# Layer three of a graph network: six normalised tiles turned through HBM and VectorE, and the aggregate's first groups moved

### Which function is being tuned?

```python
h = jnp.maximum(_layernorm(x), 0.0);  x = x + _L0_gnn_ref(h, adj, ...)   # attention weighed by adj
h = jnp.maximum(_layernorm(x), 0.0);  x = x + _L1_gnn_ref(h, adj, w)     # (adj @ h) @ w
h = jnp.maximum(_layernorm(x), 0.0);  x = x + _L2_gnn_ref(h, adj, W)     # the change is here
h = jnp.maximum(_layernorm(x), 0.0);  x = x + _L3_gnn_ref(h, adj, ...)   # two hops of a learned transition

def _L2_gnn_ref(x, adj, W):                       # x is (8, 1024, 256), adj (8, 1024, 1024)
    deg = jnp.sum(adj, axis=-1, keepdims=True)
    agg = jnp.einsum('bij,bjf->bif', adj, x) / jnp.maximum(deg, 1e-06)
    return jax.nn.relu(jnp.einsum('bnf,of->bno', jnp.concatenate([x, agg], axis=2), W))
```

### Which lines change?

Tiles 2 to 7 of the third layer are no longer turned by TensorE. Each pair of normalised tiles is stored to HBM, read back in four DMAs so that each 32x32 block of the turned tile lies in its place but unturned, and one VectorE transpose turns all blocks of the pair into `ht_work`, which shares its bytes with `ht_lo`. ScalarE copies from there to `ht_hi`, and VectorE subtracts in place. In TensorE's list T2 to T7 are gone, J1 comes after P7, and F0 and F1 stand between J1 and J2. A normalisation into a slot of `h` waits for the store of what it held. The sixth adjacency load of the fourth layer is issued with the last two, after all projections.

```diff
--- before.py
+++ after.py
@@ -32,6 +32,8 @@
 LNS = 4 * NB
 TRS = 3 * NB
 TR_LAYER = {0: 0, 2: 1, 3: 2}
+TURNED = {2: (2, 4, 6)}
+TURNS = tuple((l, j) for l in TURNED for j in TURNED[l])
 STORES = ((0, 4), (4, 6), (6, 7), (7, 8))
 
 ENDS = {0: BPC, BPC: BPC + 2, BPC + 2: NB}
@@ -57,9 +59,9 @@
 FIRST_POOL = ("B0 N0 N1 N2 N3 s0 b0 b1 b2 b3 b4 b5 b6 b7")
 BLOCKS_POOL = ("N0 N1 N2 N3 N4 N5 N6 N7 W1 W2")
 THIRD_POOL = ("N0 N1 N2 N3 N4 N5 N6 N7 W3 C0 W4 K0")
-BLOCKS_PE = ("b0 b1 b2 b3 a3 d4 d5 c4 c5 d6 c6 c7 d7 f4 f5 e4 P0 P1 f6 P2 P3 e5 T0 e6 e7 f7 J0 T1 T2 P4 P5 P6 T3 P7 J1 J2 J3 T4 T5 F0 T6 F1 J4 J5 T7 F2 F3 J6 J7 F4 F5 F6 F7")
-BLOCKS_ACT = ("N4 N5 B4 N6 B5 B6 N7 B7 A0 A1 n0 H0 n1 A2 A3 n2 H1 H2 R0 n3 H3 R1 n4 R2 n5 n6 H4 R3 n7 H5 H6 H7 R4 R5 R6 R7")
-BLOCKS_DVE = ("x4 s4 x5 x6 s5 s6 x7 s7 B4 B5 B6 B7 A0 A1 X0 S0 X1 S1 X2 S2 X3 S3 H0 A2 A3 X4 H1 X5 H2 S4 S5 H3 R0 X6 X7 S6 R1 S7 R2 H4 H5 H6 R3 H7 R4 R5 R6 R7")
+BLOCKS_PE = ("b0 b1 b2 b3 a3 d4 d5 c4 c5 d6 c6 c7 d7 f4 f5 e4 P0 P1 f6 P2 P3 e5 T0 e6 e7 f7 J0 T1 P4 P5 P6 P7 J1 F0 F1 J2 J3 F2 F3 J4 J5 J6 F4 J7 F5 F6 F7")
+BLOCKS_ACT = ("N4 N5 B4 N6 B5 B6 N7 B7 A0 A1 n0 H0 n1 A2 A3 n2 n3 H1 R0 n4 R1 n5 H2 H3 R2 n6 R3 n7 H4 H5 H6 H7 R4 R5 R6 R7")
+BLOCKS_DVE = ("x4 s4 x5 x6 s5 s6 x7 s7 B4 B5 B6 B7 A0 A1 X0 S0 X1 S1 X2 S2 X3 S3 H0 A2 A3 X4 H1 X5 S4 S5 R0 X6 X7 S6 R1 S7 Z2 H2 H3 R2 R3 Z4 H4 H5 Z6 H6 H7 R4 R5 R6 R7")
 WEIGHTS_PE = ("O4 O5 T0 P6 T1 Q6 J0 J1 T2 T3 O7 J2 J3 T4 T5 G0 I0 J4 J5 T6 T7 G1 J6 J7 G2 I1 G3 G4 G5 G6 G7 V0 V1 V2 V3 V4 V5 V6 V7")
 WEIGHTS_ACT = ("N0 N1 H0 H1 N2 N3 H2 H3 R0 R1 N4 N5 R2 R3 H4 H5 N6 C0 G0 N7 R4 H6 H7 R5 R6 G1 R7 C1 G2 E0 E1 G3 W0 W1 E2 E3 E4 W2 W3 G4 E5 G5 G6 W4 W5 G7 E6 E7 W6 K0 W7 K1 K2 K3")
 WEIGHTS_DVE = ("X0 S0 X1 S1 X2 X3 S2 S3 H0 X4 H1 X5 S4 S5 X6 R0 H2 H3 S6 X7 S7 H4 H5 R1 R2 R3 H6 H7 R4 R5 R6 R7 P0 P1 W0 W1 P2 P3 W2 W3 P4 P5 W4 W5 D0 P6 P7 W6 Y0 Y1 Y2 Y3 W7")
@@ -104,6 +106,8 @@
         p_work = at("p_work", [P, RING, CH], F32, 86 * KB)
         ht_hi = at("ht_hi", [P, FB, N], F32R, 92 * KB)
         ht_lo = at("ht_lo", [P, FB, N], F32R, 100 * KB)
+        ht_work = at("ht_work", [P, FB, N], F32, 100 * KB)
+        turns = at("turns", [P, 2, FB, 2, P], F32, 68 * KB)
 
 
         wq_raw = at("wq_raw", [P, FB, D + 1], F32, 0)
@@ -164,6 +168,7 @@
         si_col = sb("si_col", [P, NB])
         si_rows = bv_row[0:BPC].rearrange("p (c n) -> p c n", c=2)
         si_d = nc.dram_tensor("si_row", (1, N), F32).ap()
+        h_d = nc.dram_tensor("h_rows", (len(TURNS), 2, P, D), F32).ap()
         esj = sb("esj", [P, NB])
         den = sb("den", [P, NB])
         esi = sb("esi", [P, NB])
@@ -205,6 +210,7 @@
         mul3_done, whi_done, wlo_done = sem("mul3_done"), sem("whi_done"), sem("wlo_done")
         r3_done, sj_done, esi_done = sem("r3_done"), sem("sj_done"), sem("esi_done")
         gh_done, g1_done, own_done = sem("gh_done"), sem("g1_done"), sem("own_done")
+        h_written, h_loaded, turn_done = sem("h_written"), sem("h_loaded"), sem("turn_done")
         ghi_done, glo_done, glo_late_done = sem("ghi_done"), sem("glo_done"), sem("glo_late_done")
 
 
@@ -231,6 +237,19 @@
         def tr_at(l, j):
 
             return TR_LAYER[l] * NB + j
+
+        def turned(l, j):
+
+            return j - j % 2 in TURNED.get(l, ())
+
+        def turn_at(l, j):
+
+            return TURNS.index((l, j - j % 2))
+
+        def tr_count(l, j):
+
+            done = [(k, i) for k in TR_LAYER for i in range(NB) if not turned(k, i)]
+            return done.index((l, j)) + 1
 
         def tr_bank(l, j):
             if l == 0:
@@ -311,11 +330,15 @@
                 sp.wait_ge(res_read, L1)
                 for s in range(NV, NV + 5):
                     load_adj(s)
-                sp.wait_ge(res_done, L1 + NB)
-                load_adj(NV + 5)
+                for l, j in TURNS:
+                    if l == 2:
+                        turn_h(l, j)
                 sp.wait_ge(pj_done, 2 * NB)
-                for s in range(NV + 6, 2 * NV):
+                for s in range(NV + 5, 2 * NV):
                     load_adj(s)
+                for l, j in TURNS:
+                    if l == 3:
+                        turn_h(l, j)
                 sp.wait_ge(setup_p, SETUP_P)
                 for c in range(2):
                     si_row(c)
@@ -330,6 +353,20 @@
                     (wk10_raw[:], halves(wk10_d)), (bk3_raw[:], bk3_d.partition_broadcast(P)),
                 ):
                     sp.dma_start(dst, src).then_inc(w_more_loaded, 16)
+
+            def turn_h(l, j):
+
+                k = turn_at(l, j)
+                slot = (l * NB + j) % HRING
+                sp.wait_ge(*h_ready(l, j + 1))
+                sp.dma_start(h_d[k].rearrange("a p d -> p a d"), h[:, slot:slot + 2]).then_inc(h_written, 16)
+                sp.wait_ge(h_written, 16 * (k + 1))
+                if k >= 2:
+                    sp.wait_ge(turn_done, k - 1)
+                for b in range(4):
+                    sp.dma_start(turns[32 * b:32 * b + 32, k % 2].rearrange("c f a (n d) -> c f a n d", d=32),
+                                 h_d[k].rearrange("a (n c) (f b d) -> b c f a n d", c=32, f=FB, b=4)[b]
+                                 ).then_inc(h_loaded, 16)
 
             def si_row(c):
 
@@ -488,14 +525,21 @@
                 if before == 1:
                     act.wait_ge(rlo_done, q - HRING)
                 elif before >= 0:
-                    act.wait_ge(tr_done, tr_at(before, k) + 1)
+                    if turned(before, k):
+                        act.wait_ge(h_written, 16 * (turn_at(before, k) + 1))
+                    else:
+                        act.wait_ge(tr_done, tr_count(before, k))
                 src = x_in if l == 0 else x
                 sc.activation(h[:, (q - 1) % HRING], src[:, j], ACT.Relu, bias=nmr[:, j:j + 1],
                               scale=rstd[:, j:j + 1]).then_inc(h_done, 1)
 
             def ht(l, j):
 
-                act.wait_ge(tr_done, tr_at(l, j) + 1)
+                if turned(l, j):
+                    act.wait_ge(turn_done, turn_at(l, j) + 1)
+                    sc.copy(ht_hi[:, :, blk(j)], ht_work[:, :, blk(j)]).then_inc(hthi_done, 1)
+                    return
+                act.wait_ge(tr_done, tr_count(l, j))
                 src = ps[:, tr_bank(l, j), 0:D].rearrange("p (a n) -> p a n", a=FB)
                 if l == 0:
                     sc.activation(ht_hi[:, :, blk(j)], src, ACT.Relu).then_inc(hthi_done, 1)
@@ -698,9 +742,19 @@
                 ve_.tensor_scalar(h[:, j % HRING], x_in[:, j], mv[:, j, 0:1], rstd[:, j:j + 1],
                                   ALU.subtract, ALU.mult).then_inc(h_dve_done, 1)
 
+            def turn(l, j):
+
+                k = turn_at(l, j)
+                dve.wait_ge(h_loaded, 16 * 4 * (k + 1))
+                ve_.transpose(ht_work[:, :, j * P:(j + 2) * P], turns[:, k % 2].rearrange("p f a n -> p f (a n)")).then_inc(turn_done, 1)
+
             def ht(l, j):
 
                 dve.wait_ge(hthi_done, tr_at(l, j) + 1)
+                if turned(l, j):
+                    ve_.tensor_tensor(ht_lo[:, :, blk(j)], ht_work[:, :, blk(j)], ht_hi[:, :, blk(j)].bitcast(F32),
+                                      ALU.subtract).then_inc(htlo_done, 1)
+                    return
                 src = ps[:, tr_bank(l, j), 0:D].rearrange("p (a n) -> p a n", a=FB)
                 if l == 0:
                     ve_.scalar_tensor_tensor(out=ht_lo[:, :, blk(j)], in0=src, scalar=0.0,
@@ -900,8 +954,9 @@
                      "H": lambda j: ht(0, j), "t": t_split, "R": lambda j: right(0, j), "M": product, "L": p_split,
                      "A": split_adj, "x": res0, "s": lambda j: stats(1, j), "B": h_split}
             blocks = {"x": res0, "s": lambda j: stats(1, j), "B": h_split, "A": at_split, "X": res1,
-                      "S": lambda j: stats(2, j), "H": lambda j: ht(2, j), "R": lambda j: right(2, j)}
-            weights = {"X": res2, "S": lambda j: stats(3, j), "H": lambda j: ht(3, j), "R": right3, "P": product3,
+                      "S": lambda j: stats(2, j), "Z": lambda j: turn(2, j),
+                      "H": lambda j: ht(2, j), "R": lambda j: right(2, j)}
+            weights = {"X": res2, "S": lambda j: stats(3, j), "Z": lambda j: turn(3, j), "H": lambda j: ht(3, j), "R": right3, "P": product3,
                        "W": w_split, "D": divide, "Y": res3a}
             last = {"K": split_g, "D": divide, "Y": res3a, "X": res3b}
             for order, step in ((FIRST_DVE, first), (BLOCKS_DVE, blocks), (WEIGHTS_DVE, weights), (LAST_DVE, last)):
@@ -975,7 +1030,10 @@
                 elif (l, j) == (2, 5):
                     pe.wait_ge(atlo_done, 4)
                 elif l == 0 and j >= 6 or l > 0 and j >= 2 or l == 3:
-                    pe.wait_ge(htlo_done, tr_at(l, j) - 1)
+                    i = j - 2
+                    while turned(l, i):
+                        i -= 2
+                    pe.wait_ge(htlo_done, tr_at(l, i) + 1)
                 for fb in range(FB):
```

(5 more changed lines are left out.)

### Where does the old version spend its time?

The page is one execution under the profiler, slowest core; times in us unless marked ns, Lnnn a source line. Parts: engine busy times, 40 slices in busy tenths (PEclk is TensorE's granted clock), DMA queues, the critical chain, the costliest instruction groups (busy, mean ns, idle before and its releaser), DMA issues.

```text
span 201.9 us, 3523 instructions; the slowest of 8 cores (201.1 to 201.9 us)
## 1 busy us (share of the span) xinstructions
PE 197.2 (98%) x1286; PEld 180.3 (89%) x1286; DVE 131.2 (65%) x315; ACT 99.0 (49%) x218; POOL 60.6 (30%) x118
## 2 busy tenths in 40 slices
PE   7999999999999999999999999999999999999993
PEld 7899889999889898888989999999889999988893
DVE  3478769677894956337762215998569899430972
ACT  2348964655677704223662320368799986030000
POOL 2223191000282007936189401754000000077000
PEclk9999999999999999999999999999999999999999
DMA  5999602200000861990040035000121000000051
GB/s 132 263 284 284 212 0 52 56 0 0 3 2 0 177 216 26 227 247 22 3 104 0 3 55 153 0 5 0 52 37 19 0 5 0 0 3 0 0 156 52
DMA packets 9456, 14.38 MB, mean 71 GB/s; under 512 B 728, under 2 KB 4448, under 8 KB 9440
## 3 DMA queue, kind: packets, MB, share of 16 engines
q1 hardware_dynamic: 9296, 14.16, 26.7%
q10 hardware_dynamic: 144, 0.01, 0.0%
HBM read 13.11 MB, written 1.05 MB: 70 GB/s over the span
## 4 chain that ended last, share of the span: by engine, by line
PE 94%; DMA 3%; DVE 0%; SPq 0%; issue 0%
PE ps L959 27%; PE ps L961 27%; PE ps L960 27%; PE ps L1052 6%; PE ps L1054 3%; DMA wk_raw<-wk_dram 3%; PE ps L980 3%; PE ps L926 1%; PE ps L952 0%; PE ps L934 0%; DVE u L811 0%; SPq L349 0%; SPq L289 0%; DVE x L819 0%; PE ps L920 0%
## 5 line engine op out<-in xcount | busy, mean ns | idle before, releaser
L493 ACT ACTIVATE h<-x,nmr,rstd 128x256 f32<-128x256 f32 x24 | 14.5, 610 | 25.9 <-POOL nmr L380 25.8
L376 POOL TENSOR_SCALAR ve<-mv 128x1 f32<-128x1 f32 x24 | 5.6, 234 | 63.2 <-DVE mv L675 62.0
L959 PE MATMUL ps<-r,a_hi 128*128 128x258 f32 (+1 forms) x72 | 20.8, 290 | 0.0
L961 PE MATMUL ps<-r,a_lo 128*128 128x258 f32 (+1 forms) x72 | 20.3, 282 | 0.0
L960 PE MATMUL ps<-r,a_hi 128*128 128x256 f32 x72 | 20.3, 282 | 0.0
L1052 PE MATMUL ps<-r,a_hi 128*128 128x512 f32 x56 | 19.6, 393 | 0.0
L961 PE MATMUL ps<-r,p_lo 128*128 128x258 f32 x64 | 18.1, 283 | 0.0
L959 PE MATMUL ps<-r_hi,a_hi 128*128 128x258 f32 x64 | 18.1, 283 | 0.0
L960 PE MATMUL ps<-r_lo,a_hi 128*128 128x256 f32 x64 | 18.1, 283 | 0.0
L959 PE MATMUL ps<-r,p_hi 128*128 128x258 f32 x64 | 18.1, 282 | 0.0
L961 PE MATMUL ps<-r_hi,a_lo 128*128 128x258 f32 x64 | 18.0, 282 | 0.0
(11 more groups left out here) (152 smaller groups left out, 617.2 us busy)
## 6 DMA issues: line engine op xcount, KB each, us to landing
adj_in<-adjT_dram SPq DMA_DIRECT2D x13, 512.0 KB, 9.3
x_in<-x_dram SPq DMA_DIRECT2D x4, 256.0 KB, 6.7
adj_x<-adjT_dram SPq DMA_DIRECT2D x2, 512.0 KB, 9.8
wk_raw<-wk_dram SPq DMA_DIRECT2D x2, 256.0 KB, 6.8
w_raw<-w_dram SPq DMA_DIRECT2D x1, 512.0 KB, 6.0
wk_raw<-wk_dram SPq DMA_DIRECT2D x1, 512.0 KB, 7.8
adj_m<-adjT_dram SPq DMA_DIRECT2D x1, 512.0 KB, 11.6
si<-si_row SPq DMA_DIRECT2D x2, 256.0 KB, 4.5
```

The costliest lines, as they stand in the source:

```text
L376: gp.tensor_scalar(ve[:, j:j + 1], mv[:, j, 1:2], LN_EPS, 1.0, ALU.add, ALU.mult).then_inc(ve_done, 1)
L493: sc.activation(h[:, (q - 1) % HRING], src[:, j], ACT.Relu, bias=nmr[:, j:j + 1], scale=rstd[:, j:j + 1]).then_inc(h_done, 1)
L959: mm(out, a_hi_, b_hi, start=first, stop=False)
L961: return mm(out, a_lo_, b_hi, start=False, stop=last)
```

### How fast was the old version?

| | |
|---|---|
| time, median of 3 | 205.34 us (205.27 to 205.42) |
| the profiled execution's own time | 203.67 us |
| its span, slowest core | 201.9 us |
| spans of the eight cores | 201.1 to 201.9 us |
| TensorE busy | 197.2 us, 98% |
| VectorE busy | 131.2 us, 65% |
| ScalarE busy | 99.0 us, 49% |
| GpSimd busy | 60.6 us, 30% |
| chain of waits, share on TensorE | 94% |
| DMA | 14.38 MB, 9456 packets, mean 71 GB/s |

### What was predicted before the run?

TensorE was taken as the limit, busy 29.60 of 29.60 us at clock 1.00. Terms: -1.4 (transposes) + 2.5 + 1 + 5 (three pairs) = +7 us, giving 212.3 us, range 208.0 to 217.0.

### Faster or slower?

Run time went up by 5.6%.

| | before | after |
|---|---|---|
| time, median of 4 | 205.31 us (203.47 to 205.42) | 216.32 us (215.41 to 217.17) |
| ratio after / before, 95% interval | | 1.0558 (1.0485 to 1.0631) |
| profiled execution, slowest core's span | 203.67 us, 201.9 us | 216.43 us, 214.6 us |
| spans of the eight cores | 201.1 to 201.9 us | 210.6 to 214.6 us |

A forecast was written before the change was run, and what follows sets the result against it.

The forecast's parts named there:

- The transposes give back 1.4 us: Third layer, TensorE: removing the turns of six tiles, 12 overlapping transposes, was to gain 1.4 us in full.
- The first pair makes J2 wait 2.5 us: TensorE before tile 2's projection: store 2.5, reads 5.5, turn 0.6, splits 0.8 us start it near 107, not 104.6 us.
- The middle pair loses 1 us: Second of the three pairs sent through HBM in the third layer: TensorE was to lose about 1 us waiting for it.
- The last pair loses 5 us or more because tile 7 is normalised behind R3: After tile 3's projection: a chain of some 11.5 us against 5.7 us of TensorE work, so 5 us or more lost.
- An idle TensorE may be granted less clock: After TensorE's waits in the third layer: a lower granted clock was called possible, with no size given.
- The adjacency loads have slack: The later adjacency loads were said to have slack; no cost was put in the sum.

### Why was the prediction right in its direction, and where its sum was short?

The main cause of the 11.0 us: TensorE, which never waited in this stage before, now waits for pairs of tiles that make a trip through HBM. With VectorE turning straight from the normalised tiles and no transfers, the kernel took 206.4 us and not 216.3, so waiting for the trip is 9.9 of the 11.0. With all transfers running but nobody waiting for them it took 206.5, so it is not their traffic. The prediction of 212.3 us (208.0 to 217.0) had this cause and both places; the time is 4.0 us above its middle. In what follows J2 is the projection of tile 2 on TensorE, and so on; R3 is the split of tile 3's result; F7 is the last step that adds a tile to the aggregate; the stage goes from J0 to the end of F7.

Set beside the sum, in means over the eight cores, the trip cost 3.2 us up to J2, 0.8 from there to J3, 4.2 to J6 and 2.0 behind it (the kernel after less the one without transfers). The new order without any trip cost 1.0, where a gain of 1.4 was predicted. So the sum of 7 us was short by 2.4 us for the order, 2.0 for the clock behind J6 and 1.5 for the first pair, and 1.0 and 0.8 too dear for the middle and the last pair. That these errors partly cancel is luck.

- *The transposes give back 1.4 us.* Of the terms this one was furthest off. Taken alone it was slightly too much: from J0 to J1 the kernel after, with two turned tiles fewer in between, takes 4.65 us where before took 5.03 on core 0, so 0.19 us a tile and 1.1 for six. But it assumed that nothing else in the new order costs anything, and without the trip the kernel was still 1.1 us slower than before.
- *The first pair makes J2 wait 2.5 us.* 2.6 to 4.05 us by core. The reads were sized at 5.5 us from issue; on the slowest core they took 6.4 (99.82 to 106.18 us), 3.45 of it for issuing the four DMAs one after another. VectorE's two subtractions then took 3.56 us instead of 0.8 (over 3 us on five cores, 1.6 on one, 0.76 on two), which held J3 more than J2 and was not foreseen at all.
- *The middle pair loses 1 us.* It lost nothing: TensorE has no wait before J4 on any core.
- *The last pair loses 5 us or more because tile 7 is normalised behind R3.* 4.0 us idle on the slowest core, up to 5.5 on another. The chain from J3's end, sized at 11.5 us, took 11.0 on the slowest core; TensorE's work beside it, sized at 5.7, took 7.0, part of it at half clock. With tiles 6 and 7 normalised early the kernel took 212.7 us, 3.6 less, 3.2 of it in the stage from J3 on, so the placing was a good part of it; the hole did not close, since the three trips stand one behind another in the list of the engine that issues them.
- *An idle TensorE may be granted less clock.* This was said, but the sum had it at nothing, and it is the second term that left it short. The granted clock fell to 0.50, the 1.2 GHz level, at the first hole on six cores and at the second on all eight, and some 5.8 us of TensorE's work on the slowest core was lost there. The Trainium skill says the same in TensorE: Matmul & The Clock Gate, section "What's actually happening": the gate has two levels and idle time lowers it; the trace agrees, with matmuls of 512 columns 0.43 us apart and not 0.23. With matmuls on zeros filling most of the holes the clock stayed at 1.00 on seven cores, and the kernel took 214.3 us, 2.0 less. The second slow stretch delayed everything behind it, 2.0 us from J6 to the end of F7 (10.85 us, and 8.84 without transfers). The first was hidden where TensorE would otherwise have waited longer for the third pair, but not in J3, behind which tile 7 is normalised: with the holes filled that pair's store was issued 0.6 us sooner after J3's start. Its trip was then 1.5 us longer, for which no run has the reason, so 2.0 us is what the clock is shown to cost, and its full price may be higher.
- *The adjacency loads have slack.* Right: from the end of F7 to the end it is 78.7 us before and after.

Part of the 2.4 us of the order has a shown cause. Without transfers the stage took 28.2 us, 2.1 more than the 27.3 of before less the 1.1 of the transposes; the profile lists 1.3 us of it as TensorE's waits, the largest behind a pair of subtractions on VectorE that took 2.17 us and not 0.76. With GpSimd's weight splits held back as well, each subtraction took 0.42 us again, the stage 27.0 us and the kernel 204.6 us, ratio 0.9973 (0.9943 to 1.0003). The 0.9 us that then still lack to the full gain are open. Holding GpSimd back in the kernel with the trip brought nothing: 217.1 us.

### What carries over to other kernels?

Where TensorE is never idle, moving 1 us of work off it pays only if what replaces it is ready before TensorE comes to it; compare the whole trip, issue times and the order of the issuing engine's list included, with the work that stands between. Price every hole twice, as idle time and as half clock behind it. Leave out of the second only work that a later wait hides, and check that no step which starts the awaited chain, as J3 here, is among it. An operation that moves from a PSUM operand to two SBUF operands can meet GpSimd, so look at what GpSimd runs at that moment.

### What did the hardware show that was not expected?

VectorE's subtraction into `ht_lo` took 0.42 us in the kernel before, with one operand in PSUM, also beside GpSimd's subtraction of two SBUF operands. Core 7 of that kernel, all eight of them:

```profile
L710 DVE TENSOR_TENSOR ht_lo<-ps,ht_hi x8: 389/424/426, 94.4 to 112.1; 128x256 fp32r<-128x256 f32 x8
```

With both operands in SBUF it waits for GpSimd's instruction. Timelines of GpSimd and VectorE, kernel after, core 0:

```profile
107.09 1.04 POOL L465 CAST wk_hi<-wk_raw 128x1024 fp32r<-128x1024 f32 x1
108.21 2.43 POOL L466 TENSOR_TENSOR wk_lo<-wk_raw,wk_hi 128x1024 fp32r<-128x1024 f32 x1
...
107.36 3.56 DVE L755 TENSOR_TENSOR ht_lo<-ht_work,ht_hi 128x256 fp32r<-128x256 f32 x2 [0.47 <-ACT ht_hi L540]
```

```profile
L755 DVE TENSOR_TENSOR ht_lo<-ht_work,ht_hi x6: 417/426/2600, 107.4 to 123.6; 128x256 fp32r<-128x256 f32 x6
```

The longer of the two, 2600 ns, starts at 108.33 us, 0.12 us behind GpSimd's subtraction, and ends at 110.92 us, 0.28 us after GpSimd's instruction does at 110.64. The Trainium skill, SBUF — State Buffer, section "SBUF: two separate sides", says that VectorE with two SBUF inputs and a GpSimd instruction that reads SBUF share a port as an exclusive lock for the whole instruction. The trace agrees, and removing the cause shows it: with GpSimd's splits held back all six took 418 to 426 ns.

The clock and the holes are not in step, and the cores differ. On core 0 the first hole ended at 108.46 us and TensorE had been at work again for about a microsecond, at full pace, when the granted clock fell (0.82 in the microsecond from 109, 0.50 in the next); on core 5 it fell inside the same hole, near 107. The second time it fell inside the hole on core 0 too (0.64 from 123 to 124). Each time it stayed at half for 6 to 7 us on core 0, TensorE being busy for most of them; after the first hole it did so for about half as long on cores 1, 2 and 4 and not at all on cores 3 and 6. Cores 4 and 6 both waited 2.6 us there, and the clock fell on core 4 alone.

A single read is short: 512 runs of 128 bytes landed 2.3 to 3.6 us after their issue. The trip is long because its parts stand one behind another: for the third pair on core 0 2.06 us for the store, 1.96 until the last of the four reads was issued, 2.89 for that one to land.
